# Slice extremes by masked copies on VectorE, and readouts added a row at a time

## What was changed

Five things change. The slice candidates leave GpSimd: VectorE takes the maximum of RUN and the new values for all slices, and copies it into RUN where the slice was chosen. This comes right after the values, in the step of batch b-3, so the fifth lag and one step of the pipeline go. The readout of a row fills both banks and is added by one instruction of 1024 columns, which also gives the row's sum; the next row's readout waits for it. TensorE's order within a row is readout, turn h, key, turn h, a turn of the next context or x, key, in the last step of the readout too; ScalarE takes in that order. GpSimd computes the x statistics' root before it splits the context.

```diff
-LAGS = range(-1, 5)
+LAGS = range(-1, 4)
...
         ORDER = [(0, "x2"), (0, "x3"), (0, "x4"), (1, "pt"), (3, "oht"),
-                 (0, "x5"), (0, "x6"), (3, "look"), (0, "x7"), (2, "h0"), (2, "h1"), (2, "h2"),
-                 (2, "h3"), (-1, "ctx0"), (2, "h4"), (2, "h5"), (-1, "ctx1"), (2, "h6"),
-                 (-1, "x0"), (2, "h7"), (-1, "x1")]
+                 (0, "x5"), (0, "x6"), (3, "look"), (0, "x7"), (2, "h0"), (2, "h1"),
+                 (-1, "ctx0"), (2, "h2"), (2, "h3"), (-1, "ctx1"), (2, "h4"), (2, "h5"), (-1, "x0"),
+                 (2, "h6"), (2, "h7"), (-1, "x1")]
...
-                    wait_apart(pool, x1_half, 2 * R * (b + 1), p_apart)
-                    chain.link(nc.gpsimd.tensor_tensor(SM[:, :], OSUM[:, :, 0], OSUM[:, :, 1], ALU.add))
+                    wait_apart(pool, x1_row, R * (b + 1), p_apart)
...
-            def candidates(st):
-                if st.on(4):
...
-                    chain.link(nc.gpsimd.tensor_scalar(PEN[:, :, :], OH[:, k, :, 0, :], -1.0, BIG,
-                                                       ALU.add, ALU.mult))
...
-                    for w in range(2):
-                        chain.mark(nc.gpsimd.tensor_tensor(
-                            CAND[:, w, :, :], OH[:, k, :, 0, :],
-                            V[:, st.batch(4) % 2, w, :].unsqueeze(2).to_broadcast([P, R, NT]), ALU.mult))
...
-                        nc.gpsimd.tensor_tensor(CAND[:, w, :, :], CAND[:, w, :, :], PEN[:, :, :],
-                                                ALU.add).then_inc(cand_ready, 1)
...
                 y0_slices_of(st)
-                candidates(st)
                 first_output(st)
+                x_rstd(st)
                 split_context(st)
-                x_rstd(st)
...
-                if last_at(st, 1):
-                    for i in range(R):
+                for i in range(R):
+                    take_h(st, 2 * i)
+                    take_h(st, 2 * i + 1)
+                    if i < 2 and st.on(-1):
...
+                        take(st, f"ctx{i}", CT[:, 4 * i:4 * i + 4, :].rearrange("p c k -> p (c k)"))
+                    if i >= 2:
+                        take_x(st, i - 2, -1)
+                    if i < R - 1 or last_at(st, 1):
                         square(st, i, 1)
...
+                    if i > 0 or st.after(1, 1):
+                        pe.wait_ge(x1_row, R * b + i)
+                    rows, k = slice(i * P, (i + 1) * P), b % 2
+                    for h in range(2):
+                        cols = slice(h * HALF, (h + 1) * HALF)
+                        nc.tensor.matmul(OB[h], PTH[:, rows], CTXH[:, k, cols], start=True, stop=False)
+                        nc.tensor.matmul(OB[h], PTH[:, rows], CTXL[:, k, cols], start=False, stop=False)
+                        mm = nc.tensor.matmul(OB[h], PTL[:, rows], CTXH[:, k, cols], start=False, stop=True)
+                    mm.then_inc(o_full, 1)
...
-                if last_at(st, 1):
-
-                    for n in range(2 * R):
-                        readout(st, n)
-                for c in range(NC - 1):
-                    if not last_at(st, 1):
-                        readout(st, c)
-                    turn_h(st, c)
-                    if c > 0:
-                        key(st, c - 1)
...
+                for i in range(R):
+                    readout(st, i)
+                    turn_h(st, 2 * i)
+                    if i > 0:
+                        key(st, 2 * i - 1)
+                    turn_h(st, 2 * i + 1)
+                    if i < 2:
+                        turn_context(st, i)
+                    else:
+                        turn_x(st, i - 2, -1)
+                    key(st, 2 * i)
                 key(st, NC - 1)
...
-                    nc.vector.scalar_tensor_tensor(X[:, k, i, cols], OB[n % 2], COEF[:, i:i + 1],
-                                                   X[:, k, i, cols], ALU.mult, ALU.add,
-                                                   accum_out=OSUM[:, i, h:h + 1]).then_inc(x1_half, 1)
+                    nc.vector.scalar_tensor_tensor(X[:, k, i, :], OBW, COEF[:, i:i + 1], X[:, k, i, :], ALU.mult,
+                                                   ALU.add, accum_out=SM[:, i:i + 1]).then_inc(x1_row, 1)
...
-            def take_candidates(st):
...
+            def run_slices(st):
...
+                    chain.link(nc.vector.tensor_tensor(CAND[:, :, :, :], RUN[:, :, :, :],
+                                                       V[:, :, :].unsqueeze(3).to_broadcast([P, 2, R, NT]), ALU.max))
+                    chosen = OH[:, st.slot(3), :, 0, :].bitcast(U16).unsqueeze(1).to_broadcast([P, 2, R, NT])
+                    nc.vector.copy_predicated(RUN[:, :, :, :], chosen, CAND[:, :, :, :]).then_inc(ran, 1)
...
                 x_stats(st, 0)
                 slices(st)
+                run_slices(st)
                 add_readout(st, 0)
+                x_stats(st, 1)
                 add_readout(st, 1)
-                x_stats(st, 1)
+                x_stats(st, 2)
                 add_readout(st, 2)
+                x_stats(st, 3)
                 add_readout(st, 3)
...
```

More of the change, by code:

```diff
@@ L195, in build_kernel @@
         RUN = sb("RUN", [P, 2, R, NT], F32)
-        PEN = sb("PEN", [P, R, NT], F32)
         ST1 = sb("ST1", [P, R, 2, 6], F32)
@@ L207, in build_kernel @@
         COEF = sb("COEF", [P, R], F32)
-        OSUM = sb("OSUM", [P, R, 2], F32)
         SQ = sb("SQ", [P, R], F32)
@@ L231, in build_kernel @@
         Y1 = sb("Y1", [P, R, DS], F32)
-        V = sb("V", [P, 2, 2, R], F32)
+        V = sb("V", [P, 2, R], F32)
         IDENT = sb("IDENT", [P, P], F32)
@@ L325, in build_kernel @@
         OB = [PS[:, 5 + n, :] for n in range(2)]
+        OBW = PS[:, 5:7, :].rearrange("p n d -> p (n d)")
         RUNT = PS[0:NT, 4, 0:2 * P].rearrange("p (w n) -> p w n", w=2)
@@ L356, in build_kernel @@
         o_full = sem("o_full")
-        x1_half = sem("x1_half")
+        x1_row = sem("x1_row")
         squares = sem("squares")
@@ L371, in build_kernel @@
         slice_done = sem("slice_done")
-        cand_ready = sem("cand_ready")
         ran = sem("ran")
@@ L549, in _ @@
                 nc.gpsimd.memset(BITS[:, n:n + 1], bit).then_inc(consts, 1)
-            chain = Chain(pool, p_chain, {0: 1, 2: 13, 3: 1, 4: 3}, NB, 0, p_apart, always_apart=True)
+            chain = Chain(pool, p_chain, {0: 1, 2: 12, 3: 1}, NB, 0, p_apart, always_apart=True)
             with pool.If(general_flag(pool)):
@@ L568, in split_context @@
                     if b >= 2:
-                        wait_apart(pool, o_full, 2 * R * (b - 1), p_apart)
+                        wait_apart(pool, o_full, R * (b - 1), p_apart)
                     nc.gpsimd.tensor_scalar(high, context, 1.0, 0.0, ALU.mult, ALU.add).then_inc(ctx_high, 1)
@@ L602, in coefficient @@
                     if st.after(1, 1):
-                        wait_apart(pool, x1_half, 2 * R * b, p_apart)
+                        wait_apart(pool, x1_row, R * b, p_apart)
                     nc.gpsimd.tensor_tensor(COEF[:, :], REC[:, :], TGV[:, bass.ds(b, 1)].to_broadcast([P, R]),
@@ L638, in y0_slices_of @@
                                             ALU.add).then_inc(y0s_done, 1)
-            def candidates(st):
-                if st.on(4):
[L642 to L645, removed]
-                    chain.link(nc.gpsimd.tensor_scalar(PEN[:, :, :], OH[:, k, :, 0, :], -1.0, BIG,
-                                                       ALU.add, ALU.mult))
-                    wait_apart(pool, ran, st.batch(4) + 1, p_apart)
-                    for w in range(2):
-                        chain.mark(nc.gpsimd.tensor_tensor(
-                            CAND[:, w, :, :], OH[:, k, :, 0, :],
-                            V[:, st.batch(4) % 2, w, :].unsqueeze(2).to_broadcast([P, R, NT]), ALU.mult))
-                    chain.wait()
-                    for w in range(2):
-                        nc.gpsimd.tensor_tensor(CAND[:, w, :, :], CAND[:, w, :, :], PEN[:, :, :],
-                                                ALU.add).then_inc(cand_ready, 1)
             def first_output(st):
@@ L799, in square @@
                     b = st.batch(lag)
-                    act.wait_ge(x1_half, 2 * R * b + 2 * i + 2)
+                    act.wait_ge(x1_row, R * b + i + 1)
                     if i == 0 and st.on(-1):
@@ L832, in step @@
                     if st.after(1, 1):
-                        act.wait_ge(o_full, 2 * R * st.batch(1))
+                        act.wait_ge(o_full, R * st.batch(1))
                     n, count = bank(st, "pt")
@@ L846, in step @@
                 third_row(st)
-                if last_at(st, 1):
-                    for i in range(R):
-                        square(st, i, 1)
[L850 to L861, removed]
+                for i in range(R):
+                    take_h(st, 2 * i)
+                    take_h(st, 2 * i + 1)
+                    if i < 2 and st.on(-1):
```

(59 more changed lines are left out.)

## What the kernel has to compute

```python
x1 = x + tanh(g_xattn) * attention(layernorm(x), ctx, mask)      # 128 keys

xf = layernorm(x1)
xn = layernorm(xf) * gamma + beta
tile_idx = ...            # argmax of sign(xn) @ signatures, one of 64
x_slice = xn[16 values of tile_idx]
tok_min, tok_max = x_slice.min(axis=1), x_slice.max(axis=1)
tile_min = where(onehot, tok_min, inf).min(axis=1)     # over all 8192 tokens
tile_max = where(onehot, tok_max, -inf).max(axis=1)
u = clip((x_slice - tile_min[idx]) / (tile_max[idx] - tile_min[idx] + 1e-8), 0, 1 - 1e-6)
delta = spline(u, tile_idx) * output_scale[tile_idx]
y = xf + scatter(delta)      # into the token's 16 columns
out = x1 + tanh(g_ffn) * y
```

## Where the time went without the edit

| what | before |
|---|---|
| median (lowest to highest) | 598.65 us (598.65 to 601.64) |
| the profiled execution: time, span | 599.09 us, 597.3 us |
| busy: TensorE matmul, VectorE, ScalarE, GpSimd | 463.5, 456.9, 358.4, 459.9 us |
| busy share: the same four | 78%, 76%, 60%, 77% |
| readout addition on VectorE (L1325), 128 of 512 columns | 93.1 us, 739 ns each |
| idle before the readout additions, mostly for TensorE | 22.3 us |
| idle of ScalarE before the signs of h, for TensorE | 45.7 us |

### Its profile

One profiled execution on the slowest core, in us unless ns is written; L12 is line 12 of the kernel. 1 busy time (PEld: TensorE's weight loads), 2 busy tenths in 40 slices (PEclk: granted clock), 3 DMA queues, 4 the chain that ended last, 5 costly groups with the idle time before them and its releaser, 6 DMA issues.

```text
span 597.3 us, 11004 instructions
## 1 busy us (share of the span) xinstructions
PE 463.5 (78%) x3576; PEld 372.3 (62%) x3576; DVE 456.9 (76%) x1071; ACT 358.4 (60%) x675; POOL 459.9 (77%) x617
## 2 busy tenths in 40 slices
PE   1999999999999989998989899999837732654400
PEld 1988788878778777887877778778625511221100
DVE  3339798979797978779797979797974575999990
ACT  1468779777877768686778777877635610223200
POOL 2244978898888989888888888888988483567784
PEclk9999999999999999899999999999957765789855
DMA  7741445261816253443436170712000000000082
GB/s 286 260 177 37 156 163 222 97 246 80 311 60 260 103 215 143 176 158 162 157 161 240 79 284 34 283 40 104 2 1 1 1 1 1 5 3 6 7 333 98
DMA packets 19387, 76.88 MB, mean 129 GB/s; under 512 B 6064, under 2 KB 7040, under 8 KB 17280
## 3 DMA queue, kind: packets, MB, share of 16 engines
q1 hardware_dynamic: 17376, 75.73, 33.1%
q0 software_dynamic: 1664, 0.43, 0.4%
q10 hardware_dynamic: 288, 0.00, 0.0%
HBM read 42.17 MB, written 33.98 MB: 127 GB/s over the span
## 4 chain that ended last, share of the span: by engine, by line
POOL 39%; PE 23%; DVE 16%; issue 16%; ACT 3%; DMA 1%; POOLq 1%; ACTq 0%; DVEq 0%
POOL X L675 7%; PE PS L967 7%; POOL CTXL L573 5%; PE PS L980 4%; DVE XH L1528 4%; PE PS L946 3%; POOL out_dram L709 3%; POOL CTXH L571 3%; POOL RR L591 3%; POOL CAND L656 2%; DVE XH L1519 2%; PE PS L1031 2%; POOL RX L682 2%; POOL CAND L651 2%; POOL XH L613 2%
## 5 line engine op out<-in xcount | busy, mean ns | idle before, releaser
L967 PE MATMUL PS<-CT,XT 128*128 128x128 f32 x1024 | 139.5, 283 | 1.7 <-ACT XT L746 1.7
L967 PEld LDWEIGHTS PS<-CT,XT 128*128 128x128 f32 x1024 | 127.2, 196 | 7.7 <-ACT XT L746 3.8
L746 ACT ACTIVATE SG<-PS,GB 128x512 f16<-128x512 f32 x128 | 99.2, 778 | 45.7 <-PE PS L980 44.6
L1325 DVE SCALAR_TENSOR_TENSOR X<-PS,COEF,X 128x512 f32<-128x512 f32 x128 | 93.1, 739 | 22.3 <-PE PS L1033 20.8
L1354 DVE COPY_PREDICATED XH<-KBITS,XH 128x1024 f32<-128x1024 int32 (+2 forms) x192 | 90.7, 544 | 3.5 <-DVE XH L1354 0.4
L980 PE MATMUL PS<-IDENT,XH 128*128 128x128 f32 x512 | 81.5, 285 | 11.0 <-issue 9.9
L709 POOL DMA_INDIRECT out_dram<-XH,IDX x52 | 61.7, 1186 | 31.7 <-DVE XH L1538 17.4
L1372 DVE BATCH_NORM_STATS2 ST<-X 128x6 f32<-128x512 f32 x128 | 81.7, 682 | 4.2 <-DMA X<-in_x_dram 4.2
L675 POOL TENSOR_SCALAR X<-X,YA,YC 128x1024 f32<-128x1024 f32 x64 | 80.4, 1273 | 4.8 <-POOL YC L665 4.8
L746 ACT ACTIVATE XT<-PS 128x512 f32<-128x512 f32 x128 | 74.1, 600 | 16.4 <-PE PS L946 14.7
L980 PEld LDWEIGHTS PS<-IDENT,XH 128*128 128x128 f32 x512 | 63.3, 146 | 29.0 <-issue 15.5
(11 more groups left out here) (167 smaller groups left out, 877.0 us busy)
## 6 DMA issues: line engine op xcount, KB each, us to landing
X<-in_x_dram SPq DMA_DIRECT2D x16, 2048.0 KB, 7.8
out_dram<-X SPq DMA_DIRECT2D x64, 512.0 KB, 3.0
CTX<-in_ctx_dram SPq DMA_DIRECT2D x16, 512.0 KB, 8.2
out_dram<-XH,IDX POOLq DMA_INDIRECT x52, 2.1
SLOPE<-L_ffn_spline_slopes_dram SPq DMA_DIRECT2D x1, 64.0 KB, 4.8
XN<-_L_ffn_spline_bases_dram SPq DMA_DIRECT2D x1, 64.0 KB, 2.2
XN<-L_ffn_spline_slopes_dram SPq DMA_DIRECT2D x1, 64.0 KB, 2.3
G<-in_g_xattn_dram ACTq DMA_DIRECT2D x1, 0.5 KB, 3.0
```

The source lines that it names most:

```text
L746: nc.scalar.activation(out, source, function, **more).then_inc(bank_free, 1)
L967: mm = nc.tensor.matmul(keys[:, i, :], XT[:, c % 4, i * P:(i + 1) * P], CT[:, c, :], start=False, stop=(c == NC - 1 and i == R - 1))
L1325: nc.vector.scalar_tensor_tensor(X[:, k, i, cols], OB[n % 2], COEF[:, i:i + 1], X[:, k, i, cols], ALU.mult, ALU.add, accum_out=OSUM[:, i, ...
```

## On the chip

The kernel now needs 0.74% more time.

The changed kernel takes 604.51 us (602.18 to 604.97), the kernel before 598.77 us over its runs beside it. Over all runs the ratio is 1.0074, 95% interval 1.0055 to 1.0093. It is slower by 0.7%, where about 38 us less had been forecast.

What follows compares the result with a forecast made beforehand. The prediction took GpSimd to bound the steady 28.0 us turn; relieving it would save 2.5 us over some 13 batches, about 32 us, plus 6 us at the end: 598.65 - 38, about 560 us, range 544 to 580 us.

Steps and rivals of the forecast that it cites:

- about 38 us less: Whole kernel: 32 us from the steady turns plus 6 us at the end, taking 598.65 to about 560 us.
- the turn of 25 to 26 us, 2.5 us less over some 13 batches: Steady part: a batch takes 25 to 26 us instead of 28.0, about 32 us saved over GpSimd-bound batches.
- The relief itself: Steady turn: slice candidates leave GpSimd, removing 3.48 us and about half a microsecond more; GpSimd alone turns in about 24.
- the coupling of three nearly equal engines: New steady limit: GpSimd about 24 us, VectorE about 23.25, TensorE an estimated 23 to 25, together 25 to 26.
- The source of the gain: Steady turns: taking the slice candidates off GpSimd, the limit there, brings about 32 us.
- The 6 us at the end: Last batch, gathered slice to running maximum: VectorE needs an estimated 3 us without the GpSimd detour, saving about 6.
- VectorE's 23.25 us: Steady turn: VectorE gains a maximum and masked copy, loses a maximum, merges eight additions into four; busy time about unchanged.
- The way to a slower time that was named: Steady readouts: TensorE stalls about 1.4 us before each of four rows; turn 29.6 us, about 613 us; slower 0.04.

Runs made afterwards that it cites:

- the six instructions: Changed kernel, root/split order kept, with the key's bits masked by six one-tensor constant instructions instead of one two-tensor instruction: 610.28 us.

## Review

### Why the prediction was wrong

The main cause of the slower time is one pair of lines that the prediction passed over: GpSimd computes the root of the x statistics before it splits the context, no longer after. With the split put back ahead of the root and nothing else undone, the changed kernel took 572.52 us instead of 604.51, and with these two alone exchanged, the kernel before took 619.96 us instead of about 599.5. The rest of the change is worth some 27 us, and the exchange, made on top of it, costs 32 us.

How it does so is shown only in part. The root waits for VectorE's statistics of the batch, which come late in a step. The split does not need them, and used to run ahead of the root, without a wait. In the new order it stands behind that wait, which was 7.1 us in the whole run before and came to 62.6 us. Two things follow, and no run separates them:

- GpSimd's next task, the statistics of x1, stands behind the split. Those statistics lead to the normalized rows, to VectorE's next step, to TensorE's readout and back to VectorE's statistics of x. So the 3.5 us of the split (1.06 + 2.41) entered a chain that goes round once a batch; its links add up to 27.45 us, the turn of the changed kernel.
- The split now runs beside two small VectorE instructions, the softmax bias and the masked bits, and these took 0.81 and 1.65 us in a turn instead of 0.17 us each. With the split first the turn was 1.7 us shorter, and all of this lies on VectorE between its statistics of x and its normalized row, where the two stand; its wait for GpSimd's factors is 0.72 us with either order. In the steady turns the timelines thus speak more for this second way.

In the kernel before, the same exchange cost 20 us, and the 12.5 us of them that fell on the steady turns came in yet another way. GpSimd was still full there, and where TensorE's granted clock stayed at 1.00 the turns took 27.9 to 28.4 us, no longer than without the exchange. The other six of eleven, with a granted clock of 0.83 to 0.89, took 29.7 to 30.9 us. In one of them TensorE had waited 2.9 us for the later normalized rows before the clock fell.

Point by point:

- The step that failed is the turn of 25 to 26 us, 2.5 us less over some 13 batches, for the change as a whole. Its sum had no term for the exchange of root and split, though that is one of the five changes: it stood at nothing, without a reason. With the exchange the turn measured 27.45 us, without it 25.76 us; up to the reduction after the last batch the exchange cost 30.7 us, 17.1 of them in the steady turns and the rest in the fill, the last turn and the end. The relief itself went as foreseen: GpSimd was busy for 21.8 us of a turn, not 24.7. The prediction counted what the change removes and adds, and did not follow what each moved instruction waits for, nor what it then runs beside.
- The turn of 25 to 26 us, from the coupling of three nearly equal engines, was right for the change without the exchange: it measured 25.76 us in one window and 26.07 us in the mean, which includes two turns of over 27 us at a granted clock of 0.94.
- The source of the gain was right. The slice extremes alone, in the kernel before, brought it to 567.72 us.
- The 6 us at the end were right in themselves: from the gathered slice to the finished maximum it took 2.8 us instead of 9.4. They are not seen in the time, because the last batch's slice was gathered 11.3 us later. With the slice extremes alone they are: from the last batch's softmax bias to the reduction it took 55.9 us instead of 61.8.
- That VectorE's 23.25 us would "stay about the same" failed: it was busy for 24.93 us of a turn, and 31 us more in all. The new work is not the reason; with the split first it was 22.81 us. Two small VectorE instructions stretched beside GpSimd's split, the masked bits from 173 to 1458 ns and the softmax bias from 172 to 808 ns, 30.6 us together. A run meant to take the larger of the two out of that collision only moved the stretching and took 610.28 us, so its share in the 32 us is not measured.
- The way to a slower time that was named, TensorE stalled by the long additions that free both banks together, was not the one. TensorE did wait for the additions, 20.0 us in all, but with the split first it waited nearly as long, 18.4 us, in a kernel 32 us faster.
- One explanation formed from the two traces fell as well: putting the last step's order of readouts back, with the rest of the change kept, gave 605.29 us, no gain.
- The fill had been left out of the sum. It lost 7.8 us by batch 3, of which 5.0 came back with the split first.

### What to carry to other kernels

When work is taken off a full engine, reread the order of what stays on it: for each instruction ask what it waits for, whether something that could run already stands behind it, and what it will run beside on the other engines. Put work whose inputs are long there ahead of work that waits for another engine's last result. A change that bundles a relief with a reordering should be timed in its parts, since here the first was worth 32 us by itself and the second cost 20 by itself.

### What was not expected of the hardware

Tiny VectorE instructions lasted here until the GpSimd instruction beside them ended. VectorE's timeline of the kernel after (start us, us, then line, operation and shapes):

```profile
302.64 0.81 DVE L1257 SCALAR_TENSOR_TENSOR NBIAS<-MX,RX 128x4 f32<-128x4 f32 x1
...
304.43 1.65 DVE L1307 TENSOR_TENSOR KBITS<-KINT,BITS 128x24 int32<-128x24 int32 x1
```

In the kernel after, the masking of 24 values a partition started at 304.43 and took 1.65 us, to 306.08; GpSimd's split had started at 303.63 and ended at 306.04. The softmax bias likewise ended at 303.45, as did the split's first instruction (302.40 + 1.05). Where the split ran earlier, both took 0.17 us. It goes the other way too: GpSimd's two instructions on 4 columns at 306.42 and 307.53 took 1.14 and 1.26 us beside VectorE's masked copies, where 0.20 to 0.22 us were enough in the kernel before.

The Trainium skill says in "SBUF — State Buffer", section "Who interferes with whom", that the two engines share a pair of ports that one of them holds for a whole instruction, that a VectorE instruction with two SBUF inputs meets GpSimd's reads there, and that the later one is fully blocked. The trace agrees for the masked bits, which read two tensors and ended 0.04 us after GpSimd's instruction. The same section counts `tensor_scalar`, the form with a constant that the six instructions have, among those that can take the pair in a two-port mode when their operands meet its conditions. With the six in place, the longest took 1.63 us where the median was 0.16 us, so here that form did not escape either.
